# Transpose mode, a partial sum on VectorE and float32r gates in a graph and expert layer

## The diff under test

`x1` goes to the result banks with `is_transpose=True`. VectorE sums tiles 0 to 3 of `x1` into one tile, and TensorE takes the mean from that tile and tiles 4 to 7. The diagonal matrices of the gates are built as a float32r high part and a low part, two for each half, and their products with ones cover all 128 columns at once instead of two strips of 64 in float32. The second half's diagonals, the low part of b2 and the b2 products each move to a later place.

```diff
--- before.py
+++ after.py
@@ -107,7 +107,8 @@
         nat = res
         prob = sb("prob", [P, 4, 4, N])
         probT = sb("probT", [P, 4, 4, N])
-        gate_diag = prob[0:N, 0:2].rearrange("p g h n -> p (g h) n")
+        diag_hi = v_hi[0:N, :, :]
+        diag_lo = v_lo[0:N, :, :]
         scratch = sb("scratch", [P, P + 2 * N])
         hot = sb("hot", [P, EC * N], BF16)
         b2_all = sb("b2_all", [P, D])
@@ -129,7 +130,8 @@
         br_sb = sb("br_sb", [N, EXPERTS])
         ident = sb("ident", [P, P])
         mean_w = sb("mean_w", [P, P])
-        ones = sb("ones", [N, P])
+        ones_r = sb("ones_r", [N, P], F32R)
+        ones = ones_r[:, :].bitcast(F32)
         mhalf = sb("mhalf", [N, 1])
 
         ecol = sb("ecol", [P, 3, EC], I32)
@@ -245,6 +247,7 @@
         ao_ready = sem("ao_ready")
         tile_done = sem("tile_done")
         x1_ready = sem("x1_ready")
+        x1_part_ready = sem("x1_part_ready")
         x1_mean_done = sem("x1_mean_done")
         x1_centered = sem("x1_centered")
         x1_squared = sem("x1_squared")
@@ -354,7 +357,7 @@
         @block.gpsimd
         def _(pool):
             pool.memset(mean_w[:, :], 1.0 / D).then_inc(mean_w_ready, 1)
-            pool.memset(ones[:, :], 1.0).then_inc(const_done, 1)
+            pool.memset(ones, 1.0).then_inc(const_done, 1)
             pool.memset(mhalf[:, :], -0.5).then_inc(const_done, 1)
             for c in range(EC):
                 last = pool.memset(weight_of_col[:, c:c + 1], 2.0 * DIGIT ** c)
@@ -715,6 +718,9 @@
 
             dve.wait_ge(xb_ready, 1)
             residual(chunk_done, done_count(WO, 0), 0, 4, tiles(acc[0], 4))
+            dve.wait_ge(x1_ready, 1)
+            dve.tensor_reduce(part[:, 1], x1[:, 0:KG, :].rearrange("p t n -> p n t"), axis=AX_X, op=ALU.add)\
+                .then_inc(x1_part_ready, 1)
             residual(tile_done, 1, 4, 6, tiles(acc[1], 2))
             residual(tile_done, 2, 6, 7, tiles(aux[0], 1))
             residual(chunk_done, done_count(WO, 1), 7, 8, tiles(aux[2], 1))
@@ -757,9 +763,12 @@
 
             def gate_diagonals(h):
 
-                dve.tensor_tensor(gate_diag[:, KG * h:KG * (h + 1)], ident[0:N, 0:N].unsqueeze(1).to_broadcast([N, KG, N]),
-                                  gate[:, KG * h:KG * (h + 1)].unsqueeze(2).to_broadcast([N, KG, N]), ALU.mult)\
-                    .then_inc(diag_ready, 1)
+                for to, from_ in ((diag_hi, gate_hi[:, :].bitcast(F32)), (diag_lo, gate_parts[:, 2 * EXPERTS:STACK])):
+                    last = dve.tensor_tensor(to[:, KG * h:KG * (h + 1)],
+                                             ident[0:N, 0:N].unsqueeze(1).to_broadcast([N, KG, N]),
+                                             from_[:, KG * h:KG * (h + 1)].unsqueeze(2).to_broadcast([N, KG, N]),
+                                             ALU.mult)
+                last.then_inc(diag_ready, 1)
 
             def hidden(h):
                 dve.wait_ge(chunk_done, done_count(W1, h))
@@ -780,20 +789,21 @@
             gate_logits()
             gate_weights()
             gate_split()
+            dve.wait_ge(parts_ready, 1)
             gate_diagonals(0)
-            gate_diagonals(1)
             dve.wait_ge(x1_rstd_done, 1)
             then(dve.tensor_copy(rstd[:, 1], stat[:, 256:256 + N]))
             hidden(0)
-            dve.wait_ge(low_rows_ready, 1)
-            dve.wait_ge(b2_hi, 1)
-            dve.scalar_tensor_tensor(b2_stack, b2_stack.bitcast(F32), low_rows[STACK_ROWS, :], b2_sb,
-                                     ALU.mult, ALU.add).then_inc(b2_split, 1)
+            gate_diagonals(1)
             weigh(0)
             hidden_lo(0)
             hidden(1)
             split_lo(32)
             weigh(1)
+            dve.wait_ge(low_rows_ready, 1)
+            dve.wait_ge(b2_hi, 1)
+            dve.scalar_tensor_tensor(b2_stack, b2_stack.bitcast(F32), low_rows[STACK_ROWS, :], b2_sb,
+                                     ALU.mult, ALU.add).then_inc(b2_split, 1)
             hidden_lo(1)
             split_lo(35)
             for i, (lo, hi) in enumerate(OUT_PARTS):
@@ -999,16 +1009,19 @@
             quad_chunk(26, wo_low, ao, ready_heads)
 
             def x1_mean(kt):
-                last = strips(stat, 0, mean_w, x1[:, kt], kt == 0, kt == KT - 1)
+                last = strips(stat, 0, mean_w, x1[:, kt], kt == KG, kt == KT - 1)
                 if kt == KT - 1:
                     last.then_inc(x1_mean_done, 1)
 
             def after_wo_tile(t, last):
                 if t > 0:
                     last.then_inc(tile_done, 1)
-                    pe.wait_ge(x1_ready, t)
-                    for kt in ((), range(4), range(4, 6))[t]:
-                        x1_mean(kt)
+                if t == 2:
+                    pe.wait_ge(x1_ready, 2)
+                    x1_mean(4)
+                    x1_mean(5)
+                    pe.wait_ge(x1_part_ready, 1)
+                    strips(stat, 0, mean_w, part[:, 1], False, False)
 
             quad_chunk(27, wo_high, ao, after_tile=after_wo_tile)
 
@@ -1016,7 +1029,8 @@
 
                 to = w2_bank if kt < KG else W2_QUARTERS[(kt - KG) // PER][0]
                 first = P * (kt % KG)
-                nc.tensor.matmul(to[0:N, first:first + P], x1[:, kt], ident[:, :], start=(kt in (0, 4, 6)), stop=False)
+                nc.tensor.matmul(to[0:N, first:first + P], x1[:, kt], ident[:, :], start=(kt in (0, 4, 6)), stop=False,
+                                 is_transpose=True)
 
             pe.wait_ge(x1_ready, 3)
             x1_mean(6)
@@ -1059,22 +1073,23 @@
             def gates_of(h):
 
                 pe.wait_ge(diag_ready, h + 1)
-                for j in range(0, P, STRIP):
-                    last = nc.tensor.matmul(gates_bank[h][j:j + STRIP, 0:KG * N], ones[:, j:j + STRIP],
-                                            gate_diag[:, KG * h:KG * (h + 1)].rearrange("p e n -> p (e n)"),
-                                            start=True, stop=True)
+                for d in (diag_hi, diag_lo):
+                    last = nc.tensor.matmul(gates_bank[h][:, 0:KG * N], ones_r[:, :],
+                                            d[:, KG * h:KG * (h + 1)].rearrange("p e n -> p (e n)"),
+                                            start=(d is diag_hi), stop=(d is diag_lo))
                 last.then_inc(gates_done, 1)
 
             gates_of(0)
             quad_chunk(34, quad_places(w1_bank[1]), x1c)
             pe.wait_ge(gateT_out, 1)
             gates_of(1)
-            pe.wait_ge(b2_split, 1)
-            nc.tensor.matmul(w2_bank[0:N, :], gateT, cut(b2_stack, 0), start=False, stop=False)
-            for to, first, end in W2_QUARTERS:
-                nc.tensor.matmul(to[0:N, first:end], gateT, b2_stack[:, HALF + first:HALF + end], start=False,
-                                 stop=False)
             for half in range(2):
+                if half == 1:
+                    pe.wait_ge(b2_split, 1)
+                    nc.tensor.matmul(w2_bank[0:N, :], gateT, cut(b2_stack, 0), start=False, stop=False)
+                    for to, first, end in W2_QUARTERS:
+                        nc.tensor.matmul(to[0:N, first:end], gateT, b2_stack[:, HALF + first:HALF + end], start=False,
+                                         stop=False)
                 pe.wait_ge(hid_lo, half + 1)
                 split_chunk((28, 32)[half], h_hi, h_lo, w2_bank)
                 for quarter in W2_QUARTERS:
```

## The computation

```python
def _layernorm(x, axis=-1, eps=1e-05):
    m = jnp.mean(x, axis=axis, keepdims=True)
    v = jnp.var(x, axis=axis, keepdims=True)
    return (x - m) / jnp.sqrt(v + eps)
...
        return out @ wo.T + bo
...
        logits = xf @ Wr + br
        topv, _ = lax.top_k(logits, TOPK)
        thresh = topv[:, TOPK - 1:TOPK]
        masked = jnp.where(logits >= thresh, logits, -jnp.inf)
        weights = jax.nn.softmax(masked, axis=-1)
        h = jax.nn.gelu(jnp.einsum('td,edh->eth', xf, W1) + b1[:, None, :], approximate=False)
        expert_out = jnp.einsum('eth,ehd->etd', h, W2) + b2[:, None, :]
        out = jnp.einsum('etd,te->td', expert_out, weights)
...
    x = x + _L0_gnn_ref(_layernorm(x, axis=-1), edge_index, ...)
    x = x + _L0_ffn_ref(_layernorm(x, axis=-1)[None], ...)[0]
```

## The kernel as it stood

| | |
|---|---|
| median of 3 runs | 127.36 us (127.28 to 127.49) |
| profiled execution | 126.99 us, span 125.1 us |
| TensorE busy | 120.0 us, 96% of the span |
| VectorE busy | 73.6 us, 59% |
| ScalarE busy | 48.6 us, 39% |
| granted TensorE clock | 0.9 or more in all 40 slices |
| chain that ended last | TensorE 82%, DMA 11% |
| one float32r product of 512 columns in that chain | 0.23 us |

### One profiled run, no edit

How to read it: one execution, slowest core, us unless ns; L and a number is a source line. 1 busy time by engine, 2 the same in 40 slices (tenths; PEclk the granted TensorE clock), 3 DMA queues, 4 the chain that set the end, 5 groups by cost and what they waited for, 6 DMA issues and landing times.

```text
span 125.1 us, 4274 instructions
## 1 busy us (share of the span) xinstructions
PE 120.0 (96%) x1922; PEld 102.0 (82%) x1922; DVE 73.6 (59%) x156; ACT 48.6 (39%) x88; POOL 17.9 (14%) x51
## 2 busy tenths in 40 slices
PE   6899999999999999999999999999999999999991
PEld 2489985899699969977998676799998999858891
DVE  0374849969322981453895999307934539697231
ACT  4050029006167003204999649099061123771000
POOL 7503349990000000000000000000000010000000
PEclk9999999999999999999999999999999999999999
DMA  3999999999999999999999999999996000000012
GB/s 91 433 422 408 424 422 417 419 419 380 417 422 383 417 435 411 430 417 422 422 422 422 411 419 424 252 403 417 422 422 278 34 0 5 0 5 0 0 56 70
DMA packets 6421, 39.00 MB, mean 312 GB/s; under 512 B 1210, under 2 KB 1674, under 8 KB 1796
## 3 DMA queue, kind: packets, MB, share of 16 engines
q1 hardware_dynamic: 6100, 38.49, 76.1%
q10 hardware_dynamic: 304, 0.25, 0.7%
HBM read 38.34 MB, written 0.39 MB: 310 GB/s over the span
## 4 chain that ended last, share of the span: by engine, by line
PE 82%; DMA 11%; SPq 3%; DVE 1%; issue 1%; ACT 1%; DVEq 0%
PE acc L809 41%; DMA ring<-weights 11%; PE stat L870 5%; PE stat L872 4%; PE stat L871 4%; PE aux L870 2%; PE acc L870 2%; PE acc L872 2%; PE aux L872 2%; PE aux L871 2%; PE acc L871 2%; PE aux L809 2%; SPq L337 1%; PE stat L809 1%; PE aux L943 1%; PE aux L1019 1%
## 5 line engine op out<-in xcount | busy, mean ns | idle before, releaser
L809 PE MATMUL acc<-k,ring 128*64 128x96 f32 x704 | 31.0, 247 | 0.0
L809 PEld LDWEIGHTS acc<-k,ring 128*64 128x64 f32 x704 | 29.5, 137 | 1.3 <-issue 0.8
L426 ACT CAST w_hi<-ring 128x2048 fp32r<-128x2048 f32 x10 | 18.7, 1899 | 13.3 <-DMA ring<-weights 13.2
L632 DVE TENSOR_TENSOR w_lo<-ring,w_hi 128x2048 fp32r<-128x2048 f32 x10 | 22.7, 2282 | 0.0
L809 PE MATMUL acc<-q,ring 128*64 128x96 f32 x512 | 22.4, 247 | 0.0
L809 PEld LDWEIGHTS acc<-q,ring 128*64 128x64 f32 x512 | 21.3, 137 | 1.0 <-issue 0.8
L809 PE MATMUL acc<-xc,ring 128*64 128x96 f32 x256 | 11.4, 247 | 0.4 <-DVE q L566 0.2
L809 PEld LDWEIGHTS acc<-xc,ring 128*64 128x64 f32 x256 | 10.7, 137 | 1.0 <-DMA ring<-weights 1.0
L406 POOL TENSOR_SCALAR hot<-scratch,ecol_f,code 128x96 bf16<-128x96 f32 x12 | 11.1, 935 | 3.6 <-DVE code L576 3.6
L411 POOL TENSOR_TENSOR rstd_n<-rscr_n,mhalf 96x1 f32<-96x1 f32 x1 | 0.6, 570 | 71.7 <-DVE rscr_n L730 71.7
L431 ACT CAST w_hi<-ring 128x512 fp32r<-128x512 f32 x8 | 4.4, 615 | 15.5 <-DMA ring<-weights 15.5
(11 more groups left out here) (184 smaller groups left out, 171.8 us busy)
## 6 DMA issues: line engine op xcount, KB each, us to landing
ring<-weights SPq DMA_DIRECT2D x36, 1024.0 KB, 18.7
x_sb<-xT SPq DMA_DIRECT2D x1, 240.0 KB, 3.3
out<-v2n_all SPq DMA_DIRECT2D x1, 192.0 KB, 2.1
out<-v2n_all SPq DMA_DIRECT2D x2, 96.0 KB, 1.7
x_sb<-xT ACTq DMA_DIRECT2D x1, 144.0 KB, 3.5
b_all<-b ACTq DMA_DIRECT2D x3, 32.0 KB
cols_sb<-cols SPq DMA_DIRECT2D x1, 56.0 KB, 7.2
ecol<-edge_cols SPq DMA_DIRECT2D x1, 18.0 KB, 8.4
```

The lines of the kernel that those rows point to most:

```text
L426: act.copy(w_hi[:, parts_of(c)], ring[:, c % RING]).then_inc(hi_done, 1)
L632: dve.tensor_tensor(w_lo[:, parts_of(c)], ring[:, c % RING], w_hi[:, parts_of(c)].bitcast(F32), ALU.subtract).then_inc(lo_done, 1)
L809: last = nc.tensor.matmul(to[j:j + STRIP, first:first + N], w[:, j:j + STRIP], rhs, start=start, stop=stop)
```

## On the chip

New time over old: 0.9864, so faster.

The kernel after takes 125.76 us (median of 4 runs, 125.11 to 126.14), beside 127.42 us for the kernel before (4 runs, 127.28 to 127.93). The ratio is 0.9864, 95% interval 0.9833 to 0.9895, or 1.66 us between the medians. The interval stands for a gain of 1.3 to 2.1 us. The measured time is inside the forecast range and 0.26 us above the forecast time.

What follows compares the result with a forecast made beforehand. The prediction took TensorE to bound the stretch from 91.67 us to the end: 0.5 + 1.2 + 0.75 = 2.45 us removed, 0.45 + 0.1 us returned as waits, net 1.9 us, so 125.5 us, range 124.9 to 126.3.

Steps and rivals of the forecast that it cites:

- gross 2.45 us off TensorE: TensorE time removed in the changed stretch: 0.5 us of mean products, 1.2 us of x1 transposes, 0.75 us of gate products.
- 0.55 us given back: New TensorE waits: 0.45 us ahead of the variance product and 0.1 us before the first W2 half.
- the last weights land before this stretch: Premise that weight loading is over before the changed stretch, so that TensorE bounds it from 91.67 us to the end.
- Means: x1's mean products: four tiles become one summed by VectorE, at 0.18 us a tile; removes about 0.5 us.
- Transposes: Eight x1 products to the result banks: 2.09 us become 0.88 us at 0.11 us each; removes 1.2 us.
- Gates: Gate products: 0.80 + 0.65 us become four float32r products of 0.17 us, 0.70 us in all; removes 0.75 us.
- The wait ahead of the variance product: TensorE arrives 3.65 us after the mean's last tile, the VectorE and ScalarE chain takes about 4.1; 0.45 us wait.
- The wait ahead of W2: Before the first W2 half, TensorE arrives about when the hidden values' low part is ready; a further 0.1 us.
- VectorE's later b2 rows: The delayed b2 rows on VectorE finish ahead of their use; no time charged.
- The strongest case against: VectorE's added work delays hidden low parts; TensorE waits over 2 us ahead of W2 chunks: 127.8 us; slower, chance 0.03.

## Review

### Why the prediction was right, and where its steps missed

The forecast was 125.5 us, 1.9 us less than before, from a gross 2.45 us off TensorE with 0.55 us given back. Measured were 125.76 us, 1.66 us less (ratio 0.9864, interval 0.9833 to 0.9895), and 1.58 us less in the trace's stretch from x1's second output tile to the last product (30.90 to 29.32 us). The main cause of the gain is as forecast: TensorE is the limit from there to the end, and work left it. Put in alone on the kernel before, the transposes shortened that stretch by 0.87 us, the mean by 0.49 us and the gates by 0.35 us, and the kernels took 126.55, 126.77 and 127.07 us beside 127.26 (the last difference is not clear of noise). The three add up to 1.71 us; the 0.87 us of the transposes holds 0.14 us of unchanged products that happened to run faster, and without it they make 1.57. There is one trace of each kernel, and unchanged products ahead of the transposes varied by 0.1 to 0.3 us between them, so no sum below is surer than that.

The forecast also said that the last weights land before this stretch. They do not: the DMA share is 1.00 from 91.67 to 94.88 us and 0.30 from there to 99.47. It does no harm, since no wait of TensorE for a transfer shows in the stretch, before or after.

- **Means, forecast 0.5 us: right in size, partly by luck.** 12 records left TensorE, worth 0.49 us at 16 in 0.66 us, and the stretch to the first product into the result banks fell from 2.61 to 2.10 us. The forecast had no wait here, and there is one: VectorE's sum took 0.85 us instead of 0.75, the residual of tiles 4 and 5 behind it ended at 92.55 us, the weights for their mean products loaded at 92.60, and the 48 records took 2.10 us where 1.98 would do. That 0.12 us is hidden because the kernel before lost 0.14 us in the same stretch, unexplained; the kernel with the transposes alone did not lose it.
- **Transposes, forecast gross 1.2 us: mis-sized.** The clean prices were right: 0.22 us a tile for the plain product (0.44 us for the last two of them) and 0.11 us for the transposed one. But the forecast set the eight new products at the clean price against 2.09 us of the old ones, and those hold 0.33 us (2.09 less 8 x 0.22) that is not product: TensorE there goes twice from strips of 64 columns to the whole array. Most of it stays. In the changed kernel the first two take 0.35 us, and with the router products put first, which leaves the other six in the chain, these take 0.57 + 0.22 us: 1.14 us for eight, of which 0.26 is not product, so 0.95 us left.
- **Gates, forecast 0.75 us: mis-sized, 0.37 us.** The product was priced well: leaving out a low product took 0.18 us off each pair, for the 0.17 forecast. The rest is changes of shape. Old gates were strips among strips: the second took 0.65 us and the first 0.80, 0.15 more, because it followed a whole-array transpose. New gates are whole-array, so that 0.15 us moved into the W1 chunk behind them (2.64 to 2.79 us), and the second gates got an entry of 0.17 us (0.55 instead of 0.38). Before, the b2 products behind them paid that entry (0.39 us for the first, and 0.40 for the first W2 product). Now they stand between W2 products and pay it there: they have 24 rows, the first takes 0.40 us and the W2 product behind them 0.40, where a W2 product takes 0.23. So the stretch from there to the end keeps its length (12.06 us, for 12.04). With the second gates' two products put singly between the output tiles of that W1 chunk, four changes more, the stretch grew by 0.64 us and the kernel took 126.53 us: 0.16 us a change.
- **The wait ahead of the variance product, forecast 0.45 us: right in kind, 0.2 us in size.** VectorE's centring, ScalarE's square and the 1.49 us sum take 4.04 us from the last mean product, as forecast (4.1). TensorE arrives after 3.90 us, not 3.65. Of these 0.25 us, 0.12 is the forecast's own sum: its 0.66 us for the six transposes in place of 1.48 makes 3.77 us out of 4.59. The other 0.13 us is the entry from strips, which it left out. TensorE stands idle for 0.14 us, and the variance product takes 0.33 instead of 0.26 us. With the transposes alone the interval was 4.02 us; with the 0.47 us of router products put ahead of the variance the stretch fell by 0.21 us (the kernel's time, 125.91 us, shows no gain).
- **The wait ahead of W2, forecast 0.1 us: did not come.** VectorE ended the first hidden low part at 108.84 us, TensorE loaded the weights for the first W2 product at 108.97 and was through with the gates at 109.30. It would have come had the gates been as cheap as forecast: with the low gate products left out, TensorE waited 0.2 us there. VectorE's later b2 rows delay nothing: in the changed kernel they end at 113.33 us, and the b2 products begin at 114.91.

The sum again: 1.9 less the 0.25 and 0.38 us overstated, plus the 0.34 us of waits overstated (0.55 less 0.21), is 1.61 us, and the trace has 1.58. The new wait of the means (0.12 us) is not in that sum and is offset by the 0.14 us that the kernel before lost. That the total came nearer than two of its terms is luck: what TensorE kept and what it did not have to wait for had opposite signs, and most of both came from the changes of shape that the forecast had left out. The strongest case against, that VectorE's added work holds TensorE up by over 2 us, did not arise: the added sum ran under an output tile, and the W2 stage kept its length.

The Trainium skill, "TensorEngine Tiling (Array Packing)", Key Properties, says that changing the tiling mode, not just the tile, drains TensorE. The trace agrees as far as it goes: the weights behind such a change are not loaded ahead (0.19 us of idle loading behind one displaced gate product), and a change costs 0.13 to 0.19 us. The Trainium skill, "FP8 and Floating Point Precision", TensorE Precision Notes, gives a true float32 product four passes through the array. The trace agrees: 0.22 us for 128 columns is 4 x 128 at 2.4 GHz (0.213 us), at a granted clock of 1.00.

### What to carry to other kernels

Where strips and whole-array products alternate, split a measured row into the products' own time (from a row of the same shape in the middle of a run of them) and the rest before replacing it: the rest belongs to the border and stays, or moves into the neighbour's row. Group products of one shape, since a single whole-array product between strips costs 0.37 us for 0.18 us of work and 0.15 us more behind it. When work leaves the limiting engine between two of its waits, time the other engines' chain between the same two points, for it is the floor of that stretch.

### What the runs showed of the hardware

- A change between strips of 64 columns and the whole array cost 0.13 to 0.19 us on each side, and it showed in the first group behind it: 0.81 instead of 0.66 us for 16 records, 0.37 instead of about 0.18 us for one product, 0.40 instead of 0.23 us for the first W2 product. A product of 24 rows between products of 128 rows cost as much: 0.40 us for it, and 0.40 instead of 0.23 for the one behind it.
- A float32 product with the identity takes half as long in transpose mode: one record and 0.11 us for 128 columns, instead of two records and 0.22 us.
- A float32r product of 384 columns costs 0.18 us in the chain, though its own record lasts 0.34 to 0.44 us.
- VectorE's sum over four tiles (384 elements of a partition, read 96 elements apart, to 96 sums) took 0.85 us, while its maximum over as many elements in a row (to 4 results) took 0.55 us. The sums over five and eight tiles took 0.98 and 1.49 us, so the time does not halve with the number of tiles.
- Unexplained: with the transposes alone, the unchanged mean products and output tiles ahead of them took 2.47 us instead of 2.61; with the low gate products left out they took 2.41 instead of the changed kernel's 2.10.
